# Group loop of a fused two-layer block in another order, three accumulator banks exchanged, two scalings moved from VectorE to GpSimd

## What was changed

The steps of all four engines get another order. On TensorE the scores (`scores`) follow the transposes of the gated output, or in group 3 stand ahead of the projections; the q and k projections of the next group go ahead of the transposes of the gated output and of the output projection; the gate projection goes to bank 7 and the values to bank 4 (exchanged), the `p_su` sums go from bank 5 to bank 4, and the second half of `l0_z` from bank 6 to bank 4. ScalarE squares the output one step later, into `t1` rather than `am`. The scaling of the probabilities by their reciprocal sum and of the gated output by its norm move from VectorE to GpSimd, the norm's two small operations one step later with them. The top-k steps are dealt out otherwise over the groups. The number of matmuls is the same.

```diff
-N_SOFT = 4
+N_SOFT = 3
-TOP_OF = {2: (0, 7), 3: (7, 17), 0: (17, 23), 1: (23, N_TOP - 1)}
+TOP_OF = {2: (0, 6), 3: (6, 14), 0: (14, 22), 1: (22, N_TOP - 1)}
-Z_BANKS = (7, 6)
+Z_BANKS = (7, 4)
...
             def l0_z(j):
-                    if c == 1:
-                        reached(pe, z_hl, j, 1, 0)
...
 # TensorE, step: transposes of qk, cumulative sums, then
-                    unit(pe, v_soft, i, g - 1, N_SOFT, N_SOFT)
+                    unit(pe, g_pr, i, g - 1, 2, 2)
                     unit(pe, v_s2, i, g - 2)
...
+                    if g == 2 and tile1:
+                        reached(pe, z_hl, i + 1, 1, 1)
                     for h in range(2):
                         ins = pe.transpose(bank[:, 5, h * P:(h + 1) * P], pr[:, h * P:(h + 1) * P], ident[:])
...
-                    unit(pe, c_qkT, i, g, 2, 2)
                 if g == 0 and has_before(i):
...
                     ins.then_inc(p_down, 1)
+                if now:
+                    unit(pe, c_qkT, i, g, 2, 2)
...
-                    unit(pe, v_sg, i, g)
+                    unit(pe, c_v, i, g)
+                    if g == 2 and tile2:
+                        reached(pe, z_sb, i + 2, 2, 2)
                     for h in range(GH):
                         ins = mm(bank[:, 4, h * P:(h + 1) * P], qkT[:, 512 + h * P:512 + (h + 1) * P], qkT[:, h * P:(h + 1) * P], True, True)
                     ins.then_inc(p_a, 1)
-                if prv2:
-                    unit(pe, v_og, i, g - 2)
...
-                    ins.then_inc(p_ogT, 1)
+                if g == 3 and tile1:
+                    unit(pe, c_cs, i, g)
+                    l0_xT(i + 1)
                 if prv:
...
                     ins.then_inc(p_w2, 1)
-                if g == 3 and tile1:
-                    unit(pe, c_ogT, i, g - 2)
-                    l0_xT(i + 1)
+                def scores():
+                    unit(pe, v_a, i, g)
+                    unit(pe, v_su, i, g - GROUPS)
...
+                    ins.then_inc(p_ok, 1)
+                    for h in range(GH):
+                        ins = mm(bank[:, 4, 256 + h * M:256 + (h + 1) * M], qk[:, 512 + h * P:512 + (h + 1) * P], es[:, g % 2, h * M:(h + 1) * M], True, True)
+                    ins.then_inc(p_su, 1)
+                if now and g == 3:
+                    scores()
...
+                    project(bank[:, 0, :], 0, n1)
+                    project(bank[:, 1, :], 1, n1).then_inc(p_qk, 1)
+                if prv2:
+                    unit(pe, g_og, i, g - 2)
...
+                    for h in range(GH):
+                        ins = pe.transpose(bank[:, 3, h * P:(h + 1) * P], o_gated[:, o_slot(h) * P:(o_slot(h) + 1) * P], ident[:])
+                    ins.then_inc(p_ogT, 1)
+                if now and g != 3:
+                    scores()
                 if prv2:
                     unit(pe, c_ogT, i, g - 2)
...
                     ins.then_inc(p_wo, 1)
-                if nxt:
...
-                    project(bank[:, 0, :], 0, n1)
-                    project(bank[:, 1, :], 1, n1).then_inc(p_qk, 1)
-                if now:
-                    unit(pe, v_a, i, g)
...
-                        ins = mm(bank[:, 5, h * M:(h + 1) * M], qk[:, 512 + h * P:512 + (h + 1) * P], es[:, g % 2, h * M:(h + 1) * M], True, True)
-                    ins.then_inc(p_su, 1)
                 if prv:
                     unit(pe, v_w2, i, g - 1)
...
-                    project(bank[:, 4, :], 3, n1).then_inc(p_g, 1)
-                    if prv:
-                        unit(pe, c_o, i, g - 1, 1, 5)
-                    if g == -1:
-                        reached(pe, z_sb, 1, 2, 2)
-                    project(bank[:, 7, :], 2, n1).then_inc(p_v, 1)
-                if g == 0 and tile2:
...
-                    l0_xnT(i + 2)
+                        reached(pe, z_sb, 1, 2, 2)
+                    if prv:
+                        unit(pe, c_o, i, g - 1, 1, 5)
+                    project(bank[:, 7, :], 3, n1).then_inc(p_g, 1)
+                    if g == 0 and tile2:
+                        unit(pe, v_s2, i, g - 1)
+                        l0_xnT(i + 2)
+                        unit(pe, v_su, i, g)
+                    project(bank[:, 4, :], 2, n1).then_inc(p_v, 1)
                 if g == 1:
...
                     if tile2:
+                        unit(pe, v_sg, i, g + 1)
                         unit(pe, c_v, i, g + 1)
                         l0_z(i + 2)
...
 # ScalarE, step: qkT, pT, esT, then csum, then
+                if prv2:
+                    if now:
+                        unit(act, g_rope, i, g, 2, 2)
+                    unit(act, c_o, i, g - 2, 1, 5)
+                    unit(act, g_r, i, g - 3, 1, 2)
+                    for w in range(GH):
+                        act.activation(t1[:, w * P:(w + 1) * P], o_sb[:, w * P:(w + 1) * P], ACT.Square,
+                                       accum_out=small[:, 4, w:w + 1]).then_inc(c_o, 1)
...
 # VectorE, step
-                if g >= 0:
-                    some(2)
-                if nxt:
+                if nxt and g != 3:
+                    next_rope()
+                    some(1)
                 if now:
                     unit(dve, p_su, i, g)
                     s = s_qk[:, g * 256:(g + 1) * 256]
-                    tt(s, s, bank[:, 5, 0:256], ALU.add).then_inc(v_su, 1)
+                    tt(s, s, bank[:, 4, 256:512], ALU.add).then_inc(v_su, 1)
...
+                if nxt and g == 3:
+                    some(1)
+                    next_rope()
...
+                if g >= 0:
+                    some(2)
...
-                    unit(dve, v_soft, i, g, 3, N_SOFT)
-                    if g == 2:
-                        some(1)
-                    unit(dve, g_pr, i, g)
-                    tt(heads(pr, M), heads(pr, M), over(small[:, 2, :], M), ALU.mult).then_inc(v_soft, 1)
...
-                if g == 1 and tile1:
-                    l0_hlow(i + 1)
                 if nxt:
                     unit(dve, c_th, i, g + 1)
                     r = sg[:, (g + 1) % 2, :]
-                    stt(r, r, 1.0, bank[:, 4, :], ALU.add, ALU.mult).then_inc(v_sg, 1)
-                if prv:
-                    unit(dve, g_r, i, g - 1, 2, 2)
-                    unit(dve, g_osg, i, g - 1)
-                    tt(heads(o_gated, P), heads(o_gated, P), over(small[:, 5, :], P), ALU.mult).then_inc(v_og, 1)
+                    stt(r, r, 1.0, bank[:, 7, :], ALU.add, ALU.mult).then_inc(v_sg, 1)
+                if g == 1 and tile1:
+                    l0_hlow(i + 1)
...
 # GpSimd, step
+                if prv2:
+                    unit(pool, c_o, i, g - 2, 5, 5)
...
+                    ts(small[:, 3, :], small[:, 4, :], 1.0 / DK, LN_EPS, ALU.mult, ALU.add).then_inc(g_r, 1)
...
+                    tt(small[:, 5, :], small[:, 3, :], half_neg[:, 0:GH], ALU.pow).then_inc(g_r, 1)
...
+                    o = o_gated.rearrange("p (h n) -> p h n", h=GH)
+                    tt(o, o, small[:, 5, :, None].to_broadcast([P, GH, P]), ALU.mult).then_inc(g_og, 1)
...
+                if now:
+                    unit(pool, v_soft, i, g, 3, N_SOFT)
+                    unit(pool, p_pT, i, g - 1)
+                    tt(pr, ox, enz, ALU.mult).then_inc(g_pr, 1)
+                    unit(pool, g_pr, i, g, 1, 2)
+                    p = pr.rearrange("p (h m) -> p h m", h=GH)
+                    tt(p, p, small[:, 2, :, None].to_broadcast([P, GH, M]), ALU.mult).then_inc(g_pr, 1)
```

More of the change, by code:

```diff
@@ L347, in build @@
         g_r = sem("g_r")
-        v_og = sem("v_og")
+        g_og = sem("g_og")
         p_ogT = sem("p_ogT")
@@ L685, in step @@
                     ins.then_inc(p_a, 1)
-                if prv2:
-                    unit(pe, v_og, i, g - 2)
-                    if now:
-                        unit(pe, c_cs, i, g)
-                    for h in range(GH):
-                        ins = pe.transpose(bank[:, 3, h * P:(h + 1) * P], o_gated[:, o_slot(h) * P:(o_slot(h) + 1) * P], ident[:])
-                    ins.then_inc(p_ogT, 1)
+                if g == 3 and tile1:
+                    unit(pe, c_cs, i, g)
+                    l0_xT(i + 1)
                 if prv:
@@ L699, in step @@
                         unit(pe, c_esT, i, g)
-                    if g == 2 and tile2:
-                        reached(pe, z_sb, i + 2, 2, 2)
                     for h in range(GH):
@@ L705, in step @@
                     ins.then_inc(p_w2, 1)
-                if g == 3 and tile1:
-                    unit(pe, c_ogT, i, g - 2)
-                    l0_xT(i + 1)
[L709 to L713, removed]
-                    for h in range(GH):
-                        ins = mm(bank[:, 2, 0:D], ogT[:, h * P:(h + 1) * P], wo[:, GH * p2 + h, :],
-                                 p2 == 0 and h == 0, p2 == GROUPS - 1 and h == GH - 1)
-                    ins.then_inc(p_wo, 1)
+                def scores():
+                    unit(pe, v_a, i, g)
+                    unit(pe, v_su, i, g - GROUPS)
```

(115 more changed lines are left out.)

2 lines of the change are left out of this document (removed).

## What the kernel has to compute

```python
def _L0_ffn_ref(x, W_syn, b_syn, W_out, b_out, gamma, beta):       # 256 -> 1024 -> 256
    z = x_flat @ ternary_quant(W_syn).T + b_syn
    topv, _ = jax.lax.top_k(z, 102)
    hidden = jnp.where(z >= topv[:, -1:], jax.nn.relu(z), 0.0)
    out = hidden @ ternary_quant(W_out).T + b_out
    return layernorm(x + out, gamma, beta)

def _L1_attn_ref(hs, Wq, Wk, Wv, Wg, Wo, Ws1, Ws2, bs2, g_norm_weight):   # H = 16, DK = DV = 128, M = 64
    q, k = _rope(hs @ Wq.T, cos, sin), _rope(hs @ Wk.T, cos, sin)
    v = hs @ Wv.T
    s = jnp.clip(hs @ Ws1.T @ Ws2.T + bs2, -32.0, 32.0)           # 64 slots of a head
    z = jax.lax.cumlogsumexp(s, axis=2)
    es, enz = jnp.exp(s), jnp.exp(-z)
    A = jnp.where(mask, jnp.einsum('bhtd,bhjd->bhtj', q, k) * DK ** -0.5, 0.0)
    ok = enz * jnp.einsum('bhtj,bhjm->bhtm', A, es)
    qv = jax.nn.softmax(ok, axis=-1)
    W2 = jnp.where(mask, jnp.einsum('bhtm,bhjm->bhtj', qv * enz, es), 0.0)
    o = jnp.einsum('bhtj,bhjd->bhtd', W2, v)
    g = hs @ Wg.T
    o_n = o * jax.lax.rsqrt(jnp.mean(o * o, axis=-1, keepdims=True) + EPS) * g_norm_weight
    return (o_n * (g * jax.nn.sigmoid(g))).reshape(B, T, H * DV) @ Wo.T

def _L1_ffn_ref(x, lut, gate_idx, up_idx, down_idx):               # 256 -> 688 -> 256, weights looked up
    return linear(silu(linear(x, gate)) * linear(x, up), down)

xn = _layernorm(x)
x = x + _L0_attn_ref(xn) + _L0_ffn_ref(xn)
xn = _layernorm(x)
x = x + _L1_attn_ref(xn) + _L1_ffn_ref(xn)
```

## The kernel as it stood

| | before |
|---|---|
| time, median of 3 | 1604.32 us (1603.07 to 1606.56) |
| the profiled execution: its time | 1603.79 us |
| the profiled execution: its span | 1602.0 us |
| TensorE (PE) busy | 1442.8 us, 90% of the span |
| VectorE (DVE) busy | 1367.9 us, 85% |
| ScalarE (ACT) busy | 575.1 us, 36% |
| GpSimd (POOL) busy | 547.1 us, 34% |
| mean granted TensorE clock | 0.982 of full speed |

### Its profile

The page is one execution under the profiler, slowest core; times in us unless marked ns, Lnnn a source line. Parts: engine busy times, 40 slices in busy tenths (PEclk is TensorE's granted clock), DMA queues, the critical chain, the costliest instruction groups (busy, mean ns, idle before and its releaser), DMA issues.

```text
span 1602.0 us, 29382 instructions
## 1 busy us (share of the span) xinstructions
PE 1442.8 (90%) x9996; PEld 1019.4 (64%) x9996; DVE 1367.9 (85%) x2016; ACT 575.1 (36%) x1852; POOL 547.1 (34%) x621
## 2 busy tenths in 40 slices
PE   3776599999999999999999999999999999999997
PEld 2332266677676766666776767666667767676775
DVE  8999879989898988889898989888898989897553
ACT  2036433333433234333334332343333343323342
POOL 2103333333434243433334342434333343423231
PEclk9999799999999999999999999999999999999998
DMA  8040000000000000000000000000000000000000
GB/s 316 30 162 26 7 1 8 4 8 0 10 0 10 0 3 7 3 7 3 7 0 10 0 10 0 3 7 3 7 3 7 0 10 0 7 0 5 1 4 4
DMA packets 20303, 27.68 MB, mean 17 GB/s; under 512 B 2277, under 2 KB 18329, under 8 KB 19242
## 3 DMA queue, kind: packets, MB, share of 16 engines
q1 hardware_dynamic: 20266, 27.20, 5.0%
HBM read 23.00 MB, written 4.19 MB: 17 GB/s over the span
## 4 chain that ended last, share of the span: by engine, by line
PE 39%; DVE 34%; issue 16%; ACT 4%; POOL 4%; DVEq 1%; DMA 0%; POOLq 0%; ACTq 0%; SPq 0%
PE bank L489 35%; DVE zbuf L1027 8%; DVE top L1030 5%; ACT arena L832 2%; DVE arena L1307 2%; DVE arena L1364 2%; POOL arena L1542 2%; DVE zbuf L1038 2%; DVE arena L1426 1%; DVE arena L1306 1%; DVE arena L1043 1%; DVE arena L1413 1%; DVE arena L1357 1%; DVE arena L1348 1%; DVE arena L1146 1%
## 5 line engine op out<-in xcount | busy, mean ns | idle before, releaser
L832 ACT ACTIVATE arena<-bank 128x512 f32<-128x512 f32 (+2 forms) x400 | 205.8, 555 | 786.6 <-PE bank L489 527.4
L489 PE MATMUL bank<-arena 128*128 128x128 f32 (+3 forms) x3072 | 385.5, 282 | 12.6 <-DVE s_qk L1374 7.0
L489 PE MATMUL bank<-w_f,x_f 128*128 128x512 f16 x1536 | 358.7, 384 | 12.5 <-DVE arena L1341 11.0
L489 PEld LDWEIGHTS bank<-arena 128*128 128x128 f32 (+2 forms) x3072 | 324.7, 182 | 63.0 <-issue 26.1
L1541 POOL TENSOR_TENSOR arena<-arena 128x512 f32<-128x512 f32 x64 | 81.3, 1270 | 759.8 <-DVE arena L1307 549.0
L1030 DVE MAX8 top<-zbuf 128x8 f32<-128x1024 f32 x208 | 253.8, 1220 | 18.5 <-DVE zbuf L1027 10.5
L489 PEld LDWEIGHTS bank<-w_f,x_f 128*128 128x128 f16 x1536 | 143.6, 99 | 193.0 <-issue 20.5
L1027 DVE MATCH_REPLACE8 zbuf<-top,zbuf 128x1024 f32<-128x1024 f32 x192 | 231.2, 1204 | 0.0
L489 PE MATMUL bank<-wo,arena 128*128 128x256 f32 x512 | 127.9, 393 | 3.7 <-ACT arena L832 0.7
L1364 DVE RECIPROCAL arena<-csum 128x256 f32<-128x256 f32 x64 | 111.2, 1738 | 0.0
L489 PEld LDWEIGHTS bank<-wo,arena 128*128 128x128 f32 x512 | 93.2, 192 | 23.6 <-ACT arena L832 13.3
(11 more groups left out here) (198 smaller groups left out, 2237.8 us busy)
## 6 DMA issues: line engine op xcount, KB each, us to landing
wo<-in_u SPq DMA_DIRECT2D x4, 512.0 KB, 5.7
x_in<-in_u SPq DMA_DIRECT2D x16, 128.0 KB, 2.0
w_f<-in_wqT SPq DMA_DIRECT2D x2, 1024.0 KB, 6.2
w_f<-in_wvT SPq DMA_DIRECT2D x2, 1024.0 KB, 5.8
xy_scratch<-wo SPq DMA_DIRECT2D x4, 512.0 KB, 10.7
wo<-in_woT SPq DMA_DIRECT2D x1, 2048.0 KB, 8.1
xy_in<-xy_scratch SPq DMA_DIRECT2D x16, 128.0 KB, 2.0
result<-x_in SPq DMA_DIRECT2D x16, 128.0 KB, 1.7
```

The costliest lines, as they stand in the source:

```text
L489: return pe.matmul(o, lhsT, rhs, start=start, stop=stop)
L832: return act.activation(o, i_, ACT.Copy, scale=scale)
```

## On the chip

Run time went down by 2.5%.

| | before | after |
|---|---|---|
| time, median | 1604.53 us (1603.07 to 1606.56) | 1564.3 us (1563.46 to 1566.35) |
| profiled execution: its span | 1602.0 us | 1561.9 us |
| TensorE busy | 1442.8 us | 1429.8 us |
| span less TensorE busy | 159.2 us | 132.1 us |
| mean granted clock | 0.982 | 0.980 |

The ratio is 0.975, with a 95% interval of 0.9733 to 0.9767. Of the 40.1 us of span, 27.1 us are TensorE's idle time and 13.0 us its busy time.

What follows compares the result with a forecast made beforehand. TensorE was taken to bound the loop over tiles, busy 188.79 of 200 us. From 1604 us, 48 us of its waits were taken off and 4 us of new waits added: 1560 us, range 1533 to 1590.

Steps and rivals of the forecast that it cites:

- VectorE's low half of hT: TensorE's wait at the second half of the synapse product: 11 of 12.9 us per 1000 won by moving bank 6 to 4.
- x_low: TensorE's 8.0 us of waits per 1000 behind x_low go under the scores of group 3: 7 us won.
- s_qk: TensorE's 4.2 us of waits per 1000 on s_qk go with bank 5: 4 us won.
- The relief of VectorE: VectorE loses two scalings of 1249 and 717 ns per group, keeping pace more easily; GpSimd has room for them.
- 34 us taken back: Sum of four cuts in TensorE's waits per 1000 us, 12, 11, 7 and 4 us; 48 us in the loop.
- ScalarE's 15.1 us: TensorE's waits on ScalarE's copies per 1000 us: 12 won by scores behind gated-output transposes and down projection not awaiting qkT.
- 4 us of new waits behind GpSimd: Allowance over the whole loop for new waits on GpSimd's longer chain, added to the time.
- All that can be won is its idle time: TensorE's matmuls stay, so only its idle 11.2 us in 200 can be won, some 78 us in the loop.
- net gain of 44 us: Over the loop, 48 us of waits won less 4 us of new waits on GpSimd's chain.
- The way to a slower kernel: GpSimd's gated-output scaling ends 1.0 us late in 64 groups: 64 us lost against 48, 1620 us; chance of slower 0.09.

## Afterwards

### Why the prediction was right, and where its steps missed

The forecast was 1560 us, in a range of 1533 to 1590; 1564.3 us were measured, 40 us less than before. The main cause is the one that it named. The new order and banks took results of other engines out of TensorE's path: per 1000 us of the loop, the waits on VectorE's low half of hT (the low-order part of the first layer's hidden values, 12.9 us), on x_low (that of the next tile's input, 8.0) and on s_qk (the running sums of earlier tiles, 4.2) went to nothing. That is the work of the order and the banks, and not of VectorE's smaller load: with only the two scalings moved to GpSimd, in the old order, the three waits stayed at 11.9, 5.5 and 3.9 us, and in the new order none of them returned with one scaling, the other, or both back on VectorE. Two of them were also put back alone. With half of the synapse product put back in bank 6 the first wait returned at 13.0 us, group 1 alone grew, by 1.2 us a tile, and the kernel took 1583.1 us. With only the scores of group 3 put back behind the projections the second returned at 14.6 us and the kernel took 1591.8 us; but of the 1.64 us a tile that this cost only 0.63 fell in group 3, and the rest came from other waits at the start of group 0.

The relief of VectorE, which the forecast took for a help with no price of its own, won time only together with the order. Moved alone to GpSimd in the old order, the two scalings cost 32 us (1639.7 beside 1607.5 us): the new work delayed the product that ScalarE waits for, and TensorE's waits on ScalarE rose from 15.1 to 46.8 us per 1000, while those on VectorE fell from 35.9 to 23.6. Another place for them in that order was not tried. In the new order they could not go back either, as far as was tried: the probabilities' scaling alone on VectorE gave 1588.1 us, the output's alone 1573.7, and both, with the output's behind a 1.7 us reciprocal, 1674.3. The parts do not add up: these single undoings come to some 4.7% of the kernel before (1.1 for the bank, 1.6 for the scores of group 3, 1.6 for the probabilities, 0.5 for the output), and the whole change is worth 2.5%.

The steps of the sum, per 1000 us:

- 34 us taken back of 40.2 us of waits on ScalarE's copies, hT, x_low and s_qk: 31.4 were, net. The three waits on VectorE are all gone. Of ScalarE's 15.1 us I took back 12; 8.8 were there afterwards, so 6.3 net. The step that failed is that these waits would go because the scores stand between the transposes of the gated output and their consumer, the output projection. Before, none of them stood there: TensorE waited for ScalarE's copies of the transposed q and k, 0.8 us a tile at the up projection of the feed-forward part in group 3, 0.3 at the product A in group 1 and 0.2 at the down projection in group 0. In group 3 these copies came behind ScalarE's Tanh, which had itself waited 1.09 us for GpSimd's product of output and gate. In the changed kernel GpSimd makes that product ahead of the probabilities, and all these waits are gone; that its earlier place did it is read from the traces and was not tested alone. The 8.8 us are a new wait, 0.69 us in group 3 of nearly every tile, at the output projection: there the change puts the scores further ahead, and nothing stands between. With the scores of group 3 put back between those transposes and the output projection that wait was gone, so the cover works where it stands. One such wait before, then one after:

```profile
872.22 2.29 PE L489 MATMUL bank<-x_f,w_lut 128*128 128x128 f16 x36 [0.81 <-ACT arena L832]
```

```profile
859.30 1.99 PE L489 MATMUL bank<-wo,arena 128*128 128x256 f32 x8 [0.69 <-ACT arena L832]
```

- 4 us of new waits behind GpSimd in the loop: mis-sized. The transposes of the gated output waited 10.4 us per 1000 us on its scaling, some 14.6 us in a loop of 1,400.
- Waits that the sum left alone: behind the gate half of the feed-forward part 4.8 us became 7.9, behind the hidden values 2.3 became 5.5; 3.7 us behind the probabilities went.
- "All that can be won is its idle time" is not right either. TensorE's waits fell from 51.0 to 32.6 us per 1000 us, which is 26 us over the loop and fits the 27.1 us by which its idle time fell. Its busy time fell by another 13.0 us, with the same 9,996 matmuls and a mean granted clock of 0.980 rather than 0.982. In the trace A and the W2 products, two pieces of 1.16 and 0.72 us before, became one of 1.80 us. That every broken piece carries such a tail is my reading and was not tested; these two give 0.08 us a time, at most some 4 us in the 48 groups that have them, so most of the 13 us stays unexplained. The Trainium skill, "Perfetto Trace Analysis", section "Identifying the Most-Contended Engine", calls matmul busy time a poor measure of how close TensorE is to its roofline, since pipelined matmuls look smaller in the trace; a busy time that moved by 13.0 us with the same matmuls agrees.

So the sum came out close by cancellation, which is luck. Over a loop of 1,400 us its net gain of 44 us was too high by 3.6 us in the four waits, by 10.6 in GpSimd's chain and by 8.8 in the waits on the gate half and the hidden values; it left out 5.2 us of waits behind the probabilities and the 13.0 us of busy time. Together that gives 39 us, beside 40 measured. The way to a slower kernel, GpSimd 1.0 us late in each of 64 groups, came true in small: 23 waits in some 47 groups, of 0.45 us (10.4 / 23).

Group 2 grew by 0.51 us a tile. 0.42 us of that is a wait on GpSimd's scaling of the output; with that scaling back on VectorE this wait was gone, but the projections of group 2 waited 0.25 us for a ScalarE copy instead, and it took 17.50 us. What the rest is stays open. What the order wins in group 0 (1.08 us a tile) was not isolated; its waits fell from about 1.0 to 0.7 us a tile.

### What to carry to other kernels

Where one engine is busy 94% and others feed it through in-order queues, ask at each of its waits what could stand between a result and its use; here a free accumulator bank gave back its whole wait, 1.2 us a tile, while a block of matmuls moved into one gap left another open (0.69 us). Find the instruction that waits before you say what will cover the wait: here ScalarE's waits stood at the copies of q and k, and not where the forecast looked. Moving work to an idle engine moves it into that engine's queue as well: look for who waits on the operation that now comes behind it. Try the offload alone as well: here it lost 32 us until the order made room for it.

### What was not expected of the hardware

A wait on TensorE can cost more than its length. With both scalings back on VectorE, TensorE stood for 3.30 us in group 1, and the granted clock was then 0.50 (1.2 of 2.4 GHz) for about 9 us of full work, which added 4.4 us. The Trainium skill, "TensorE: Matmul & The Clock Gate", section "Loop structure matters more than you think", shows a loop with a long DMA wait ahead of every matmul as one in which TensorE falls to its lower clock; the trace agrees in direction, with one wait of 3.30 us, on VectorE. With the scalings on GpSimd in the old order, a wait of 2.04 us in group 3 of one tile left the clock at 1.00, and the same wait in the next tile was followed by 0.76 and 0.61 (PEclk third from the end):

```profile
802.70:805.00 2.30, 2.27 (x37) 2.07 (x37) 0.81 (x3) 0.80 (x3) 2.22 (x5) 1.00 0.00 0
```

```profile
892.80:895.00 2.20, 2.13 (x30) 2.13 (x30) 0.67 (x1) 0.84 (x4) 2.12 (x5) 0.76 0.00 0
895.00:898.00 3.00, 3.00 (x21) 2.61 (x19) 2.85 (x5) 0.00 (x0) 0.28 (x1) 0.61 0.00 0
```

VectorE and GpSimd were slower beside each other than alone. VectorE's scaling of the probabilities took 1249 ns on average before, beside GpSimd's product, and 423 ns with it back on VectorE in the new order, where it ran alone. GpSimd's product of output and gate fell from 1509 to 1270 ns once that scaling was gone. The collision did not vanish, it moved: VectorE's threshold operation on 1,024 columns took 1810 ns in the changed kernel with GpSimd's scaling beside it, 1612 before, and 1285 with both scalings on VectorE. In one tile of the changed kernel GpSimd's product of the probabilities kept its 0.72 us, the threshold operation beside it took 1.81 us, and GpSimd's scaling behind the product took 1.48 us, where it takes 0.61 in another group, and ended 0.48 us after the threshold operation. The Trainium skill, "SBUF — State Buffer", section "SBUF: two separate sides", describes a port pair that the two engines lock in turn, the later one waiting; these times agree with that.
